# First layer's step reordered: keys and queries projected two batches ahead, values and gates between the hops of the inverse

### What does this kernel compute?

```python
h = sum(conv_w[:, i] * xp[:, i:i + L, :] for i in range(4)); h = silu(h)
q, k, v = h @ Wq, h @ Wk, h @ Wv                # 4 heads, q and k of 64, v of 128 columns
q, k = l2norm(q), l2norm(k)
beta = sigmoid(h @ Wb)
def step(S, xs):                                # one chunk of a head
    A = tril(kb @ kc.T, -1)                     # kb = kc * beta
    U = solve_triangular(eye + A, vc * beta - kb @ S, lower=True)
    o = qc @ S + tril(qc @ kc.T) @ U
    return S + kc.T @ U, o
g = h @ Wg
rms = o * rsqrt(mean(o * o) + eps)
out = (rms * norm_w * g * sigmoid(g)) @ Wo
x = layernorm(x + out)
```

### What does the change do?

TensorE projects the keys and queries of batch b + 2 at the end of step b. The values and gates of b are projected in step b itself, in one piece before the first hop and in halves between the later ones; the transposes and grams of b + 1 move up between the first hops. The output projection and its transposes come later. The hops' first products move from bank 5 to bank 6, the attention output's transposes to banks 0 and 7, the output projection to banks 2 and 3, values to bank 4 and gates to bank 1. The convolution's first tap moves from VectorE to ScalarE; VectorE's substitution begins earlier and is cut into four pieces, and the second gate and the transpose of the blocks go into the next step.

```diff
             def step(b, par, ahead, behind):
...
+                project_v(b, par, 0, 0, whole, (us, b, NC, 1))
+                if ahead:
+                    transpose_kq(nb, np_, 0)
+                project_v(b, par, 0, 1, whole, (kqn, nb, 2) if ahead else (sgs, b, NC, 1))
                 merge_xe(b)
-                if ahead and behind:
-                    project(nb, np_, 0, 0)
+                if ahead:
+                    gram(nb, np_, 0)
+                    transpose_kq(nb, np_, 1)
                 turn(b, z1, CP_Z1)
-                if ahead and behind:
-                    project(nb, np_, 0, 1)
+                project_v(b, par, 1, 0, first, (vc, b, 1))
                 merge_xex(b)
...
+                if ahead:
+                    gram(nb, np_, 1)
                 turn(b, d1, CP_D1)
...
+                project_v(b, par, 1, 0, rest)
                 quads_z(b, par)
...
+                project_v(b, par, 1, 1, first, (sgs, b, 1))
                 quads_y(b)
...
+                project_v(b, par, 1, 1, rest)
                 half_z(b, par)
                 if behind:
-                    project_out(pb, 0, 0, keys)
-                if ahead:
-                    transpose_kq(nb, np_, 1)
+                    transpose_att(pb, 0, keys)
+                    transpose_att(pb, 1)
                 half_y(b)
                 if behind:
-                    project_out(pb, 0, 1, keys)
-                if ahead:
-                    gram(nb, np_, 1)
+                    project_out(pb, 0, 0, keys)
                 u_first(b, par)
                 if behind:
+                    project_out(pb, 0, 1)
+                state(b, par)
+                if behind:
                     project_out(pb, 1, 0, keys)
...
                 key_state(b, par)
...
+                if behind:
+                    project_out(pb, 1, 1)
                 u_second(b, par)
                 output_first(b, par)
...
+                if ahead > 1:
+                    project_k(mb_, par, 0, 0, (at_los, b, 1, 1) if behind else (kqts, nb))
+                    project_k(mb_, par, 0, 1, (sgs, b))
                 output_second(b, par)
...
+                if ahead > 1:
+                    project_k(mb_, par, 1, 0, (y_s, b, 1, 1) if behind else (pts, nb))
+                    project_k(mb_, par, 1, 1, (y_s, b, 4, 1))
```

More of the change, by code:

```diff
@@ L317, in step @@
             def step(b, par, ahead, behind):
-                if ahead > 1:
+                if ahead > 1 and behind:
                     load_xt(plus(b, 2), par)
@@ L335, in _, with product, project_k, project_v @@
         def _(pe):
-            for x in (proj, tr, gp, merge_mm, tail, at_tr, wo_s):
+            for x in (proj_k, proj_v, tr, gp, merge_mm, tail, at_tr, wo_s):
                 x.open(pe)
[L339 to L351, removed]
-                cols = slice(c * P, (c + 1) * P)
[L353 to L356, removed]
+            def product(out, h, w, c, tiles):
+                cols = slice(c * P, (c + 1) * P)
+                for k in tiles:
+                    last = three_pass(pe, out, (h[0][:, k, cols], h[1][:, k, cols]), (w[0][:, k, :], w[1][:, k, :]), k == 0, k == KT - 1)
+                return last
+            def project_k(b, par, c, g, free=None):
+                w, n = ((w_kb, KB), (w_q, HK))[g]
+                if c == 0 and g == 0:
+                    after(pe, silu, b)
+                    after(pe, h_los, b)
+                if free:
+                    after(pe, *free)
+                product(bank[2 * c + g][:, 0:n], (h_hi[par], h_lo[par]), w, c, range(KT)).then_inc(proj_k.sem, 1)
+            def project_v(b, par, c, g, tiles, free=None):
+                if free:
+                    after(pe, *free)
+                last = product(bank[1 if g else 4][:, :], (h_hi[par], h_lo[par]), w_g if g else w_v, c, tiles)
+                if tiles[-1] == KT - 1:
+                    last.then_inc(proj_v.sem, 1)
             def transpose_kq(b, par, c):
                 after(pe, kqn, b, 2 * c + 2)
-                after(pe, kqts, b, c)
+                if c:
+                    after(pe, kqts, b, c)
                 for pr in range(PAIRS):
@@ L371, in gram @@
                 after(pe, kqn, b)
-                after(pe, pts, b, 2 * c)
+                if c:
+                    after(pe, pts, b, 2 * c)
                 for hh in range(H1):
@@ L384, in merge_xe @@
                 after(pe, e1s, b)
-                after(pe, gated, b, back=1)
+                after(pe, w1d, b, back=1)
                 for c in range(NC):
                     for hh in range(H1):
-                        last = pe.matmul(bank[5][quad(hh), c * P:(c + 1) * P], y16[:, c * H1 + hh, :], e1[:, c * H1 + hh, :],
+                        last = pe.matmul(bank[6][quad(hh), c * P:(c + 1) * P], y16[:, c * H1 + hh, :], e1[:, c * H1 + hh, :],
                                          start=True, stop=True)
@@ L394, in turn @@
                 after(pe, merge_cp, b, ready)
-                after(pe, w1d, b, back=1)
                 flat = src[:, :, :].rearrange("p g n -> p (g n)")
                 for c in range(NC):
-                    last = pe.transpose(bank[6][:, c * P:(c + 1) * P], flat[:, c * P:(c + 1) * P], ident[:, :])
+                    last = pe.transpose(bank[6][:, (NC + c) * P:(NC + c + 1) * P], flat[:, c * P:(c + 1) * P], ident[:, :])
                 last.then_inc(merge_mm.sem, 1)
@@ L413, in quads_z @@
                 after(pe, gks, b)
-                after(pe, merge_cp, b, CP_D1)
+                after(pe, gated, b, back=1)
                 stand_alone(pe)
@@ L455, in u_first @@
                 after(pe, y_diags, b)
-                after(pe, vc, b, 1)
-                after(pe, at_los, b, 1, 1)
+                after(pe, vc, b, 2)
                 for hh in range(H1):
@@ L502, in output_second, with transpose_att @@
                 last.then_inc(tail.sem, 1)
-            def transpose_att(b, c):
-                bk = bank[4 + 3 * c]
+            def transpose_att(b, c, keys=None):
                 after(pe, gated, b, 2 * c + 2)
+                if c == 0:
+                    after(pe, at_los, b, 1, 1)
+                    if keys:
+                        after(pe, kqts, keys, NC)
                 for k in range(KT):
-                    last = pe.transpose(bk[:, k * P:(k + 1) * P], att[:, c, k * P:(k + 1) * P], ident[:, :])
+                    last = pe.transpose(bank[7 * c][:, k * P:(k + 1) * P], att[:, c, k * P:(k + 1) * P], ident[:, :])
                 last.then_inc(at_tr.sem, 1)
             def project_out(b, c, half, keys=None):
-                bk = bank[1 - c]
                 if half == 0:
@@ L515, in project_out @@
                     if keys:
-                        after(pe, kqts if c else kqn, keys, NC)
+                        after(pe, pts, keys)
                     else:
-                        after(pe, y_s, b, 3 * (1 - c) + 1, 1 + c)
+                        after(pe, y_s, b, 3 * c + 1, 1)
                 for k in (2 * half, 2 * half + 1):
-                    last = three_pass(pe, bk[:, :], (at_hi[c][:, k, :], at_lo[c][:, k, :]),
+                    last = three_pass(pe, bank[2 + c][:, :], (at_hi[c][:, k, :], at_lo[c][:, k, :]),
                                       (w_o[0][:, k, :], w_o[1][:, k, :]), k == 0, k == KT - 1)
@@ L526, in _ @@
             pe.wait_ge(small_in, 16 * SMALL)
-            b0 = (0, 0)
+            b0, b1 = (0, 0), (0, 1)
             for c in range(NC):
                 for g in range(2):
[L530 to L538, removed]
@@ L539, in _ @@
-            for c in range(NC):
-                for g in range(2):
-                    project((0, 1), 1, c, g)
+                    project_k(b0, 0, c, g)
+            transpose_kq(b0, 0, 0)
+            transpose_kq(b0, 0, 1)
+            gram(b0, 0, 0)
+            gram(b0, 0, 1)
+            project_k(b1, 1, 0, 0, (kqts, b0))
+            project_k(b1, 1, 0, 1)
+            project_k(b1, 1, 1, 0, (pts, b0))
+            project_k(b1, 1, 1, 1)
+            pe.wait_ge(w_los, 5)
             def step(b, par, ahead, behind):
-                nb, np_, pb = plus(b, 1), 1 - par, plus(b, -1)
+                nb, np_, mb_, pb = plus(b, 1), 1 - par, plus(b, 2), plus(b, -1)
@@ L558, in step @@
-                quads_z(b, par)
-                if behind:
-                    transpose_att(pb, 0)
+                whole, first, rest = range(KT), range(KT // 2), range(KT // 2, KT)
+                project_v(b, par, 0, 0, whole, (us, b, NC, 1))
                 if ahead:
                     transpose_kq(nb, np_, 0)
-                quads_y(b)
-                if behind:
-                    transpose_att(pb, 1)
+                project_v(b, par, 0, 1, whole, (kqn, nb, 2) if ahead else (sgs, b, NC, 1))
@@ L606, in _, with convolve_first, silu_of, silu_high @@
             act.preload_act_table_set("silu_and_others")
-            for x in (silu, sqs, vc, sgs, kqts, gks, e1s, x16s, merge_cp, us, osqs, at_his):
```

(201 more changed lines are left out.)

68 lines of the change are left out of this document (20 added, 48 removed).

### Where does the old version spend its time?

One profiled execution on the slowest core, in us unless ns is written; L12 is line 12 of the kernel. 1 busy time (PEld: TensorE's weight loads), 2 busy tenths in 40 slices (PEclk: granted clock), 3 DMA queues, 4 the chain that ended last, 5 costly groups with the idle time before them and its releaser, 6 DMA issues. The chain is left out here.

```text
span 2053.6 us, 40131 instructions
## 1 busy us (share of the span) xinstructions
PE 1829.0 (89%) x13928; PEld 1510.3 (74%) x13928; DVE 1144.3 (56%) x2345; ACT 648.3 (32%) x1353; POOL 408.6 (20%) x618
## 2 busy tenths in 40 slices
PE   4888888888888888858999999999978999999998
PEld 4676767777777777646877778777757888888887
DVE  5566565655565565445777777777754233233233
ACT  4333333333333233223344353443423111111111
POOL 2223222222222222121212122121210000000000
PEclk8899898988898888878999999999978999999999
DMA  4011111110111111145454454544406011011010
GB/s 133 19 38 40 34 35 36 37 36 20 32 37 36 36 36 27 27 133 127 115 133 104 121 141 118 127 107 122 124 25 208 22 41 39 23 41 39 22 41 21
DMA packets 164434, 135.97 MB, mean 66 GB/s; under 512 B 64576, under 2 KB 134400, under 8 KB 164352
## 3 DMA queue, kind: packets, MB, share of 16 engines
q1 hardware_dynamic: 164352, 135.02, 23.9%
HBM read 56.78 MB, written 27.33 MB: 41 GB/s over the span
## 5 line engine op out<-in xcount | busy, mean ns | idle before, releaser
L92 PE MATMUL f_bank<-f_xt_hi,f_w 128*128 128x256 f32 x1024 | 292.5, 286 | 1.8 <-DVE f_xt_lo L1965 1.8
L94 PE MATMUL f_bank<-f_xt_hi,f_w 128*128 128x256 f32 x1024 | 290.5, 284 | 0.0
L93 PE MATMUL f_bank<-f_xt_lo,f_w 128*128 128x256 f32 x1024 | 288.8, 282 | 0.0
L1975 DVE TENSOR_SCALAR f_hq<-f_bank,f_b 128x256 fp8e4<-128x256 f32 x128 | 61.8, 483 | 253.2 <-ACT f_hq L1931 252.3
L92 PEld LDWEIGHTS f_bank<-f_xt_hi,f_w 128*128 128x128 f32 x1024 | 194.1, 190 | 3.9 <-issue 2.1
L93 PEld LDWEIGHTS f_bank<-f_xt_lo,f_w 128*128 128x128 f32 x1024 | 194.7, 190 | 0.4
L94 PEld LDWEIGHTS f_bank<-f_xt_hi,f_w 128*128 128x128 f32 x1024 | 192.7, 188 | 0.0
L1931 ACT ACTIVATE f_hq<-f_bank,f_b 128x256 fp8e4<-128x256 f32 x128 | 60.5, 473 | 402.8 <-PE f_bank L94 402.8
L1607 DVE TENSOR_REDUCE c_mx<-c_bank 128x2 f32<-128x512 f32 x256 | 165.7, 686 | 36.4 <-PE c_bank L1357 34.9
L1522 ACT ACTIVATE c_pt<-c_bank 128x512 f32<-128x512 f32 x256 | 132.2, 615 | 90.1 <-PE c_bank L1374 90.1
L1622 DVE RECIPROCAL c_rec<-c_bank 128x256 f32<-128x256 f32 x64 | 112.5, 1758 | 53.0 <-PE c_bank L1390 51.4
(11 more groups left out here) (222 smaller groups left out, 4456.0 us busy)
## 6 DMA issues: line engine op xcount, KB each, us to landing
c_kst<-c_k_hi SPq DMA_DIRECT2D x128, 128.0 KB, 2.4
c_qst<-c_q_hi SPq DMA_DIRECT2D x128, 128.0 KB, 3.4
d_xt<-in_xt SPq DMA_DIRECT2D x16, 518.0 KB, 3.9
d_xn<-in_x SPq DMA_DIRECT2D x16, 512.0 KB, 3.5
x_scratch<-d_x SPq DMA_DIRECT2D x16, 512.0 KB, 2.8
c_xr<-x_scratch SPq DMA_DIRECT2D x16, 512.0 KB, 4.8
c_kst<-c_k_lo SPq DMA_DIRECT2D x64, 128.0 KB, 2.4
c_qst<-c_q_lo SPq DMA_DIRECT2D x64, 128.0 KB, 3.2
```

The source lines that it names most:

```text
L92: pe.matmul(out, lhi, rhi, start=first, stop=False)
L93: pe.matmul(out, lhi, rlo, start=False, stop=False)
L94: return pe.matmul(out, llo, rhi, start=False, stop=last)
L1975: dve.tensor_scalar(hq[:, par, m, :], bank[j % 4][:, L:2 * L], b1[:, m:m + 1], 0.0, ALU.add, ALU.max, saturate=False)\
```

### What were the times without the change?

| | |
|---|---|
| time, median of 3 runs | 2055.96 us (2055.86 to 2059.47) |
| time of the profiled execution, and its span | 2055.41 us, 2053.6 us |
| TensorE busy (matmul) | 1829.0 us, 89% |
| VectorE busy | 1144.3 us, 56% |
| ScalarE busy | 648.3 us, 32% |
| GpSimd busy | 408.6 us, 20% |
| mean granted TensorE clock | 0.92 |

### What was expected?

The prediction took TensorE to bound the changed layer: 3.2 + 3.0 + 4.5 = 10.7 us a step, less new waits, leaves 8 us, 15 times, so 120 us less. It forecast 1936 us, range 1885 to 2005.

### Faster or slower?

New time over old: 0.955, so faster.

The changed kernel takes 1964.88 us (median of 4 runs, 1958.23 to 1970.26) where the kernel before took 2057.72 us (median of 4 runs): a ratio of 0.955 (95% interval 0.953 to 0.957), 92.8 us less. The predicted time was 1936 us with a range of 1885 to 2005.

The account below looks back on a forecast made before the run.

Parts of the forecast that it names:

- The wait before the first hop goes, since the hop gets another bank.: TensorE before the first hop: the 3.2 to 3.8 us wait for VectorE's second gate goes, counted as 3.2 us.
- The gram's wait for normalized keys goes, since they have a step's time.: TensorE before the first gram: the 3.0 us wait goes, as keys are projected two batches ahead.
- 4.5 us a step come back from the clock.: TensorE around both old waits: about 0.8, 2.5 and 1.2 us lost to the lower clock return.
- New waits of 2 us before the output projection and of 1 us before the key projection.: TensorE: some 2 us for the low attention output, perhaps 1 us for the low half of the convolved input.
- 8 us a step, 15 times.: Changed layer's steady steps: 10.7 us less the new waits leaves 8 us each, 120 us in all.
- Slower, by two late waits that halve the clock and by 2 us from the ordered queues.: TensorE's new waits halve the clock, VectorE's and ScalarE's queues add 2 us a step: about 2085 us; chance 0.08.

### Why was the prediction right, and where it was not?

The main cause of the gain is the clock: TensorE runs the same products at a granted clock of 0.97 where it was 0.86. It now has large products to do before the first hop, while the inverse's blocks come back, and between the later hops; of the two long waits of a step only the gram's is left. Of the 6.6 us that a steady step lost, 4.4 are the same products taking less time and 2.2 are waits. Both pieces of filling work are needed. With the first chunk's value and gate projections moved behind the first hop the kernel took 2086.3 us, more than the kernel before the change, which took 2064.0 us beside it; with the second chunk's taken from between the later hops it took 2017.6 us, with as much idle time a step (5.3 against 5.6 us) and a clock of 0.87. What keys two batches ahead, the first tap on ScalarE and VectorE's new order are worth by themselves was not tested.

- *The wait before the first hop goes, since the hop gets another bank.* It went in every steady step, but the bank was only the later of two causes. With the bank alone changed in the old kernel the wait fell from some 3.5 to 2.2 us and was then for VectorE's transpose of the inverse's blocks; the time fell by about 37 us. The rest of that wait is hidden by the two projections now put in front of the hop, which the prediction did not count, so the term was right and its reason only in part.
- *The gram's wait for normalized keys goes, since they have a step's time.* This step failed. The gram still waited 30.8 us in 10 steps, about 3.1 each, as long as before. The keys are projected early, but the second chunk is normalized on VectorE only in the gram's own step, behind one tap of the convolution of batch b + 2; that tap waits for ScalarE's first tap, which the change had moved there, and this for a load that stands in the transfer queue behind the residual's load and the inverse's way through DRAM, both of which hold the queue. With this load issued one step earlier, nothing else moved, the wait fell to 1.2 us and the kernel to 1942.7 us.
- *4.5 us a step come back from the clock.* Measured 4.4, but the agreement is in part luck. The prediction added up three stretches, which hold 10.9 us at the lower level. Worked out from the mean clock and its two levels, 0.50 and 1.00, a step of the old kernel spent some 15 us there (0.86), one of the new some 3 us (0.97). So more was lost than counted, and not all came back: the clock still falls behind a long gram's wait (0.66 in the stretch behind 3.83 us), as the prediction has it, but is at 1.00 in the next stretch, where before it stood at 0.50. That long waits alone do not set it shows in the run without work between the later hops: there the gram did not wait, and the clock was 0.87.
- *New waits of 2 us before the output projection and of 1 us before the key projection.* Both are there, with about 2.0 and 0.6 us.
- *8 us a step, 15 times.* The sum was 10.7 less 2 and 1, which is 7.7, put at 8; the steady step gave 6.6. What is missing is the gram's 3.1 us; what came unforeseen is the wait of 1.0 us before the second chunk's correction (for VectorE's update of v), which went as well. From the first batch's first hop to the last one's it is 88.9 us in 15 steps, as the first three steps gain only 3.3 us together; the first hop comes 6.0 us later (68.66 against 62.70 us), and behind the last hop 3.0 us are saved.
- *Slower, by two late waits that halve the clock and by 2 us from the ordered queues.* The two waits came, but the clock stood at 1.00 around them (373 to 378 and 383 to 393 us). The queues' order did cost time, as the gram's wait that stayed.

The Trainium skill, in "TensorE: Matmul & The Clock Gate" under "A second HAM failure mode: psum-queue depth-cycling", tells of a kernel in which TensorE idled briefly and often between groups of products, so that its clock swung between its two levels. The run without work between the later hops fits this: no wait of its hops was over 1.41 us, and the clock stood at 0.50 for 10 us from there on; but its products between the waits were small as well, which that section does not speak of.

### What carries over to other kernels?

A wait on the busiest engine is worth more than its length where the granted clock falls behind it, as here behind the gram's (0.64 and 0.50 in the old kernel), and a chain of small dependent products can cost clock without any long wait (here 44.5 against 41.2 us a step for the same products): set large independent products in front of it and between its links. Before counting a wait as removed, follow its work back through each in-order queue to the transfer that feeds it; here a load that stood behind unrelated waits of its queue cost 22 us of what projecting keys two batches ahead should have won. Ask also whether the wait is for data or for the bank: the first gram waited for keys that it does not read, since its products go into the banks where the projections of those keys still lay; whether other banks would free it was not tested. A wait put down to one engine can hide a second one right behind it, so take away the first alone before counting it all.

### What did the runs show of the hardware?

The granted clock fell from its upper level (2.4 GHz, 1.00) to its lower one (1.2 GHz, 0.50) without any wait on TensorE longer than 1.41 us: in the run without other products between the later hops TensorE was busy for 2.99 us of the 5 us before, with 72 products mostly of 32 by 32 (324 to 329 us), and then stood at 0.50 in the two stretches of 5 us behind. In the changed kernel a wait of 3.83 us was followed by 0.66 in one stretch of 5 us and 1.00 in the next, one of 2.24 us by 1.00 in both. Which of the two, the short waits or the small products, lowers the clock was not told apart.
